# Attention stage of a gated cross-attention and mixture-of-experts kernel with two buffers for rows and split probabilities

**Profile.** The page is one execution under the profiler, slowest core; times in us unless marked ns, Lnnn a source line. Parts: engine busy times, 40 slices in busy tenths (PEclk is TensorE's granted clock), DMA queues, the critical chain, the costliest instruction groups (busy, mean ns, idle before and its releaser), DMA issues.

```text
span 353.0 us, 5513 instructions
## 1 busy us (share of the span) xinstructions
PE 323.3 (92%) x1566; PEld 236.0 (67%) x1566; DVE 191.5 (54%) x500; ACT 149.3 (42%) x266; POOL 175.4 (50%) x212
## 2 busy tenths in 40 slices
PE   3779999979979989999998998999999999999991
PEld 1264867856768845576775766777877778777860
DVE  2358556996699457776489357343244334433330
ACT  1664675256454355655482452232323232323220
POOL 2626773475277361744453436544644554455323
PEclk9989999989998969999999999999999999999996
DMA  6999647507952834275355463664766556655544
GB/s 196 394 412 427 269 146 278 234 0 210 407 220 63 263 133 142 45 170 90 62 100 110 65 119 62 120 98 83 123 119 100 101 106 118 102 99 104 88 59 59
DMA packets 22156, 53.82 MB, mean 152 GB/s; under 512 B 3856, under 2 KB 3888, under 8 KB 21232
## 3 DMA queue, kind: packets, MB, share of 16 engines
q0 software_dynamic: 8800, 20.64, 33.0%
q1 hardware_dynamic: 13328, 32.83, 25.3%
HBM read 33.74 MB, written 19.73 MB: 151 GB/s over the span
## 4 chain that ended last, share of the span: by engine, by line
PE 68%; DVE 12%; DMA 6%; issue 4%; ACT 4%; POOL 3%; SPq 1%; POOLq 1%; DVEq 1%; ACTq 0%
PE ps_e L1333 30%; PE ps_a L1358 6%; PE ps_a L1353 5%; PE ps_t L1237 4%; PE ps_a L1229 4%; PE ps_a L1361 4%; PE ps_e L1147 3%; PE ps_e L1343 2%; DMA rows_sb<-x_rows 2%; DMA xT_sb<-x_cols 2%; PE ps_a L1363 2%; PE ps_e L1229 2%; PE ps_e L1158 1%; DMA xn_dram<-rows_sb 1%; DVE hots L555 1%
## 5 line engine op out<-in xcount | busy, mean ns | idle before, releaser
L1094 POOL DMA_INDIRECT out<-plain_ops,slot_tok x39 | 64.2, 1645 | 85.1 <-ACT plain_ops L942 48.0
L690 DVE SCALAR_TENSOR_TENSOR plain_ops<-plain_ops,probs_xg,ps_e 128x256 f32<-128x256 f32 x39 | 18.7, 479 | 80.4 <-ACT plain_ops L936 78.5
L1078 POOL DMA_INDIRECT probs_xg<-xn_dram,slot_tok x39 | 41.2, 1057 | 24.0 <-issue 11.9
L936 ACT ACTIVATE plain_ops<-ps_e 128x256 f32<-128x256 f32 x39 | 14.9, 383 | 84.9 <-PE ps_e L1333 84.9
L942 ACT COPY plain_ops<-ps_a 128x512 f32<-128x512 f32 x39 | 22.9, 586 | 42.3 <-PE ps_a L1363 28.7
L1333 PE MATMUL ps_e<-w,split_ops 128*128 x137 | 38.2, 395 | 0.0
L1333 PE MATMUL ps_e<-w_hi,split_ops 128*128 x78 | 36.8, 480 | 0.0
L1333 PE MATMUL ps_e<-split_ops 128*128 x136 | 35.3, 338 | 0.0
L1229 PE MATMUL ps_a<-split_ops 128*128 128x512 f32 x96 | 29.7, 456 | 4.7 <-ACT split_ops L807 4.7
L1333 PEld LDWEIGHTS ps_e<-split_ops 128*128 128x128 f32 x136 | 25.7, 189 | 5.6 <-issue 1.2
L1358 PE MATMUL ps_a<-w,plain_ops 128*128 x52 | 26.8, 596 | 2.2 <-DVE before L702 2.2
(11 more groups left out here) (175 smaller groups left out, 650.8 us busy)
## 6 DMA issues: line engine op xcount, KB each, us to landing
w<-w SPq DMA_DIRECT2D x5, 2048.0 KB, 13.6
rows_sb<-x_rows SPq DMA_DIRECT2D x8, 512.0 KB, 4.8
xT_sb<-x_cols SPq DMA_DIRECT2D x4, 1024.0 KB, 7.7
out<-rows_sb SPq DMA_DIRECT2D x8, 512.0 KB, 3.0
xn_dram<-rows_sb SPq DMA_DIRECT2D x8, 512.0 KB, 5.1
plain_ops<-ctx_cols SPq DMA_DIRECT2D x4, 512.0 KB, 7.6
w<-w SPq DMA_DIRECT2D x2, 1024.0 KB, 10.1
probs_xg<-xn_dram,slot_tok POOLq DMA_INDIRECT x39, 4.2
```

The source lines that it names most:

```text
L1078: nc.gpsimd.indirect_dma_start(xg[:, buf, :], None, xn_dram[0:rows, :], bass.IndirectOffsetOnAxis(ap=slot_tok[:, j:j + 1], axis=0)).then_i ...
L1094: nc.gpsimd.indirect_dma_start(out[0:rows, :], bass.IndirectOffsetOnAxis(ap=slot_tok[:, j:j + 1], axis=0), y_sb[:, par, :], None, compute_ ...
```

**Starting point.**

| | before |
|---|---|
| median of 3 runs (lowest to highest) | 355.28 us (354.39 to 357.76) |
| the profiled execution, its own time | 354.79 us |
| its span | 353.0 us |
| TensorE busy | 323.3 us (92%) |
| VectorE busy | 191.5 us (54%) |
| ScalarE busy | 149.3 us (42%) |
| GpSimd busy | 175.4 us (50%) |
| TensorE in the chain that ended last | 68% |
| mean granted TensorE clock | 0.968 |

**Reference program.**

```python
def _L0_xattn_ref(teacher_logits, teacher_features, Wq, bq, Wk, bk):
    query = jnp.einsum('bnc,dc->bnd', teacher_features, Wq) + bq
    key = jnp.einsum('bnc,dc->bnd', teacher_features, Wk) + bk
    energy = jnp.einsum('bnd,bmd->bnm', query, key)
    attention = jax.nn.softmax(energy, axis=-1)
    return jnp.einsum('bln,bmn->blm', teacher_logits, attention)

def _L0_ffn_ref(hidden_states, Wg, W1, W2, W3, bias):
    x = hidden_states.reshape(-1, hidden_dim)
    routing_weights = jax.nn.sigmoid(x @ Wg.T)
    _, top_k_index = jax.lax.top_k(routing_weights + bias, 2)
    ...
    h1 = jnp.einsum('th,efh->tef', x, W1)
    h3 = jnp.einsum('th,efh->tef', x, W3)
    g = jax.nn.silu(h1) * h3 * expert_w[:, :, None]
    out = jnp.einsum('tef,ehf->th', g, W2)

x = x + jnp.tanh(g_xattn[0]) * _L0_xattn_ref(_layernorm(x, axis=-1), ctx_1024, ...)
x = x + jnp.tanh(g_ffn[0]) * _L0_ffn_ref(_layernorm(x, axis=-1), ...)
```

**Patch.**

- Rows (`x_bufs`), normalised rows (`xn_bufs`) and the first layer norm's small tensors have two buffers, by the batch's parity; the split probabilities too. The room comes from weight buffers that are filled later.
- Context, queries and keys of batch 1 have buffers of their own. Its projections are issued behind the first batch's energies, and VectorE copies them out.
- Nine matmuls on a zeroed tile run at the start (`WARMING`). On ScalarE the first keys are copied out ahead of the split of the transposed rows.
- In a step, TensorE transposes the next batch's probabilities ahead of the current batch's last tile of attention (`attend(b, 3)`), no longer behind it; the filling of the routing table moves a step later. VectorE does its work in a new order, and builds the column one-hots in two operations on all eight columns at once in place of eight.
- The loads of weights are spread otherwise; the second product's weights come in four pieces.
- `SPLIT_FROM` is (3, 5, 7, 10) in place of (0, 4, 6, 9). The split of the first tile of weights (`w13_high(0)`, `w13_low(0)`) moves from the first attention step into the expert stage.
- Steps are unrolled with constants.

```diff
-SPLIT_FROM = (0, 4, 6, 9)
+SPLIT_FROM = (3, 5, 7, 10)
+WARMING = 9
...
-        ctx_sb = ctx_sb.rearrange("p (k n) -> p k n", k=KC)
+        ctx_sb, qT, kT = ([plain, other, plain, plain] for plain, other in zip(
+            parts(plain_ops, KC * N, N, N), parts(w2_raw[1], KC * N, N, N)))
...
         rows_sb = sb("rows_sb", [P, 2 * T * N])
-        x_sb, xn = (rows_sb[:, i * T * N:(i + 1) * T * N].rearrange("p (t n) -> p t n", t=T) for i in range(2))
+        xn_even = sb("xn_even", [P, T * N])
+        x_bufs = [v.rearrange("p (t n) -> p t n", t=T) for v in (w2_raw[0][:, T * N:], rows_sb[:, 0:T * N])]
+        xn_bufs = [v.rearrange("p (t n) -> p t n", t=T) for v in (xn_even[:], rows_sb[:, T * N:])]
...
+        probsT_hi, probsT_lo = ([even, odd.rearrange("p (k n) -> p k n", k=KN)] for even, odd in (
+            (probsT_hi, w13_hi2[:, 0:KN * N]), (probsT_lo, w13_hi2[:, KN * N:])))
         rows_hi = rows_sb[:].bitcast(F32R)
...
-        ps_qk = [ps_e[2], ps_e[0]]
+        ps_qk = [[ps_a[1], ps_a[0]] if b == 1 else [ps_e[2], ps_e[0]] for b in range(NB)]
         ps_energy = [ps_e[2], ps_e[0], ps_e[1], ps_e[2]]
         ps_av = [ps_a[1], ps_a[0], ps_e[0], ps_e[1]]
         ps_av_last = [ps_a[1], ps_e[0], ps_e[1], ps_a[0]]
-        ps_pT = [ps_t[0][:], ps_t[1][:]] + [i[:].rearrange("p (t m) -> p t m", t=T) for i in (ps_a[0], ps_e[2])]
+        ps_pT = [[ps_t[0][:], ps_t[1][:]] + [i[:].rearrange("p (t m) -> p t m", t=T) for i in two]
+                 for two in [(ps_e[0], ps_e[1])] + [(ps_a[0], ps_e[2])] * (NB - 1)]
         ps_gt = ps_e[2][:, 0:F].rearrange("p (k m) -> p k m", k=KF)
         ps_logit = ps_r[:, 0:T * E].rearrange("p (t e) -> p t e", e=E)
         ps_cum = ps_r[:, 64:64 + T * E].rearrange("p (t e) -> p t e", e=E)
@@ -232,11 +239,11 @@
...
+            sp.wait_ge(k_done, 1)
+            own_wait()
+            load_ctx(2)
+            for h in range(2):
+                load_x(1, h)
+            sp.wait_ge(xT_lo_ready, T)
+            own_wait()
+            load_xT(1)
+            load_w13(0)
+            load_w13(1)
+
+            for h in range(2):
+                store_rows(0, h)
+            sp.wait_ge(xT_lo_ready, 2 * T)
+            own_wait()
+            load_xT(2)
+            store_norms(0, 0)
+            reload_x(2, 0)
+            sp.wait_ge(k_done, 3)
+            own_wait()
+            load_ctx(3)
+            store_norms(0, 1)
+            reload_x(2, 1)
+            load_w2(1, 1)
+            load_w13(2)
+
+            for h in range(2):
+                store_rows(1, h)
+            sp.wait_ge(xT_lo_ready, 3 * T)
+            own_wait()
+            load_xT(3)
+            for h in range(2):
+                store_norms(1, h)
+                reload_x(3, h)
+            load_w2(0, 0)
+            load_w13(3)
+            sp.wait_ge(e_done, 2 * T)
+            own_wait()
+            load_w2(1, 0)
+
+            for h in range(2):
+                store_rows(2, h)
+            for h in range(2):
+                store_norms(2, h)
+            for h in range(2):
+                sp.wait_ge(x2_stored[h], 16 * 3)
+            own_wait()
+            load_w2(0, 1)
+            for h in range(2):
+                store_rows(3, h)
+            for h in range(2):
+                store_norms(3, h)
 
...
+            def copy_qk(b):
+
+                dve.wait_ge(small_loaded, 48)
+                dve.wait_ge(q_done, b + 1)
+                nc.vector.tensor_scalar(qT[b], ps_qk[b][0][:], bqk_sb[:, 0:1], None, ALU.add)
+                dve.wait_ge(k_done, b + 1)
+                nc.vector.tensor_scalar(kT[b], ps_qk[b][1][:], bqk_sb[:, 1:2], None, ALU.add).then_inc(kT_ready, 1)
 
...
             def col_hots(b):
 
-                for k in range(TOPK):
-                    for t in range(T):
-                        last = nc.vector.tensor_scalar(col_hot[:, k, t, :], iota_f[:], pos_col[:, k, t:t + 1],
-                                                       val[:, k, t:t + 1], ALU.is_equal, ALU.mult)
-                last.then_inc(onehot_ready, 1)
+                def over_columns(tile):
+                    return tile[:].rearrange("p k t -> p (k t)").unsqueeze(2).broadcast_to([P, TOPK * T, P])
+
+                hot = col_hot[:].rearrange("p k t r -> p (k t) r")
...
-            def step(b, first, last):
-                steps[0] = 0
-                base[0] = BASE0 if first else BASE0 + FIRST + (b - 1) * FULL
-                if last:
-                    candidates(0)
-                if last:
-                    select(0)
+            def step(b):
+
                 norm1(b, 0)
-                if last:
-                    take_blocks(0)
-                    norm1(b, 1)
-                    for t in range(2):
-                        residual(b, t, last)
-                    norm2(b, 0)
-                    turn_low(0, 0)
-                    norm2(b, 1)
-                    residual(b, 2, last)
-                    residual(b, 3, last)
-                    return
-                if first:
-                    w13_low(0, 0)
-                    w13_low(0, 1)
+                norm1(b, 1)
+                if b > 1:
+                    add_table(b - 2)
                 top(b + 1, 0)
                 top(b + 1, 1)
                 inverse(b + 1, 0)
-                norm1(b, 1)
                 top(b + 1, 2)
                 inverse(b + 1, 1)
-                if not first:
+                inverse(b + 1, 2)
+                if b > 0:
                     compare(b - 1)
-                    choose(b - 1)
-                inverse(b + 1, 2)
                 top(b + 1, 3)
                 residual(b, 0)
                 inverse(b + 1, 3)
                 residual(b, 1)
-                if not first:
+                if b > 0:
+                    choose(b - 1)
+                norm2(b, 0)
+                norm2(b, 1)
+                if b > 0:
                     positions(b - 1)
-                    row_hots()
-                    col_hots(b - 1)
-                if first:
-                    norm2(b, 0)
-                    norm2(b, 1)
                 for j in range(KN):
                     probsT_low(b + 1, j)
-                if not first:
-                    norm2(b, 0)
                 residual(b, 2)
-                if not first:
-                    norm2(b, 1)
+                if b > 0:
+                    row_hots()
                 residual(b, 3)
+                if b > 0:
+                    col_hots(b - 1)
+                    route_weights(b - 1)
                 norm2(b, 2)
-                if not first:
-                    add_table(b - 1)
                 norm2(b, 3)
-                if not first:
-                    route_weights(b - 1)
-                assert steps[0] == (FIRST if first else FULL), steps[0]
-
-            FIRST = 2 + T
-            FULL = FIRST + 12 + 5
+
+            def last_step(b):
+                add_table(b - 2)
+                candidates(0)
+                norm1(b, 0)
+                select(0)
+                norm1(b, 1)
+                take_blocks(0)
+                for t in range(2):
+                    residual(b, t, True)
+                norm2(b, 0)
+                turn_low(0, 0)
+                norm2(b, 1)
+                residual(b, 2, True)
+                residual(b, 3, True)
+
             for i in range(T):
                 top(0, i)
                 if i > 0:
                     inverse(0, i - 1)
             inverse(0, T - 1)
+            copy_qk(1)
             for j in range(KN):
                 probsT_low(0, j)
-            batches(dve, step)
-            dve_steps_before_experts = base[0] + steps[0]
...
-            def step(b, first, last):
-                if not last:
+            def step(b):
+                if b > 0:
                     evacuate_q(b + 1)
-                if last:
-                    normalise(b - 1, 2, False)
-                    normalise(b - 1, 3, False)
-                if not first:
                     evacuate_xnT(b - 1, 0, 0)
-                if not last:
                     evacuate_k(b + 1)
-                if not first:
                     evacuate_xnT(b - 1, 1, 1)
-                if not first and not last:
-                    normalise(b - 1, 2, False)
-                    normalise(b - 1, 3, False)
-                if last:
+                    normalise(b - 1, 2)
+                    normalise(b - 1, 3)
+                    shift_rows(b, 0)
+                    shift_rows(b, 1)
                     evacuate_xnT(b - 1, 2, 0)
                     evacuate_xnT(b - 1, 3, 1)
+                exponentials(b + 1, 0)
+                exponentials(b + 1, 1)
+                if b > 0:
+                    router_exp(b - 1)
+                else:
                     shift_rows(b, 0)
-                    turn(0, 0)
-                    shift_rows(b, 1)
-                    router_exp(b - 1)
-                    return
-                exponentials(b + 1, 0)
-                if not first:
```

(181 more changed lines are left out.)

203 lines of the change are left out of this document (102 added, 101 removed).

**Predicted.** The prediction took TensorE to bound the kernel, losing time to waits and the lower clock behind them. Sum: 355.3 - 2.5 - 3.4 - 8.4 - 2 + 1.3 + 1 = 341.3 us, forecast as 341 us, range 333 to 350 us.

**Outcome.** Slower: a run takes 1.0% more time than it did.

The changed kernel is slower: 356.76 us median of 20 runs (355.16 to 359.27) against 353.34 us for the kernel before beside it. The ratio is 1.010, 95% interval 1.0079 to 1.012. A median here is that of all runs, while the ratios leave out runs in a slower state, over 1.5% above the fastest of the same kernel. The profiled execution of the kernel after took 358.76 us at a span of 356.7 us.

The account below looks back on a forecast made before the run.

Parts of the forecast that it names:

- The moved weight split and the later loads cost perhaps 1 us.: Costs: moving the first weight tile's split and loading weights later adds perhaps 1 us to the sum.
- both back in each of two steps, 8.4 us: Attention steps, around 75 us: 2.5 us of TensorE idling and 1.7 us of low clock return in each of two steps.
- 2 us more in the last step: Last attention step: a further gain, estimated at 2 us.
- 2.5 us from the keys copied out earlier: Start: first energies no longer wait for ScalarE's split of transposed rows, and warm matmuls quicken first projections; 2.5 us gained.
- 3.4 us from the moved projection: Start: batch 1's projections, 3.45 us on the path, move under the first softmax, where TensorE idles; 3.4 us gained.
- The plain float32 tiles, 1.3 us at 0.22 us each: First expert blocks: six tiles in plain float32, one more pass each at 0.22 us, cost 1.3 us.
- The strongest rival that the prediction had: VectorE's new order sets the pace, wide one-hots save nothing, late weights delay first experts: 358 us; slower by over 1%: 0.05.

Follow-up runs that it names:

- the mended kernel: Changed kernel with the first tile split for block 4, not 3, and batch 0's routing table added ahead of its step's last statistics: 347.21 us, ratio to before 0.984.

**Why the prediction was wrong.**

The prediction said faster, 341 us in a range of 333 to 350 us, with a chance of 0.05 for slower. It took 14 us off a kernel of 355.3 us. The changed kernel took 356.76 us, 1.0% and 3.4 us more than the 353.34 us that the kernel before took beside it.

**Main cause.** The change moved the split of the first tile of weights, two VectorE operations of 2.29 us each, out of the first attention step to the place where VectorE also makes batch 2's one-hots, under the third expert block. A copy of 0.42 us that TensorE needs stands behind them all. TensorE waits 2.98 us and then runs at 1.2 GHz for about 10 us. With the split one block later, a change of one number, the kernel took 351.46 us, 5.3 us less than changed and less than before. With this move made alone in the kernel before, it took 356.59 us, 3.6 us more. So this move is what turned the change into a loss. It is not the larger part of what the prediction missed: that lies in the attention stage, of which 16.3 us were expected (2.5 + 3.4 + 8.4 + 2) and 3.0 us were there when the first expert block was gated.

**The step that failed: "The moved weight split and the later loads cost perhaps 1 us."** The split was priced as an amount of work and not by the place in VectorE's queue where it lands. It cost 5.3 us. VectorE was busy for 54% of the whole kernel before, which looks like an engine with room; in that one block it had none. The move also made a gap elsewhere smaller: from the gating of block 4 (counted from 0) to the end the changed kernel needs 191.9 us (356.7 - 164.80) against 194.1 us before. Before, a gating product stood behind a part of the fourth tile's split and the last batch's row one-hots, and TensorE waited 1.36 us for it, until 187.93 us. The kernel before with the move alone needs 192.6 us, so most of these 2.2 us come with the move; the reason is read from the traces and was not tested by itself.

**The larger step that failed: "both back in each of two steps, 8.4 us", and "2 us more in the last step".** Here the prediction held that the reload of the rows, the serial chain's memory part, leaves TensorE idle, and that two buffers end this. The reload did leave the chain: from the projection of batch 2 to that of batch 3 it took 26.0 us (38.93 to 64.92) in place of 31.6 us. But that gain of 5.6 us, of which 0.9 us is only the table's products standing elsewhere, did not last, since VectorE's part of the same chain stayed and grew a wait of its own. TensorE's routing logits waited 4.31 us for VectorE's addition of the routing table, ran at half clock, and the lead fell from 14.1 to 5.8 us by the energies of batch 3. In the second of the two steps nothing came back: TensorE idled 2.20 us before and 2.21 us after, now for VectorE's one-hots. With the table added earlier the kernel took 354.28 us, 2.5 us less, and a new wait of 2.4 us came through GpSimd's queue. So an order was mended and the next link of the same chain was met. With this and the later split together the kernel took 347.21 us, 9.5 us less than changed. Even so its first expert block was gated only 5.1 us earlier than in the kernel before (128.64 and 133.71 us), where 16.3 us were expected.

**The start, 2.5 us from the keys copied out earlier and 3.4 us from the moved projection, was right in kind and too small:** the projection of batch 2 began 8.4 us earlier. The first energies began 3.3 us earlier (9.72 in place of 13.05 us). TensorE's granted clock was 1.00 all the way from 0 to 60 us, where before it was 0.85 between 20 and 30 us, a gain that the sum did not have.

**The plain float32 tiles, 1.3 us at 0.22 us each, were priced somewhat high.** In the second block four plain tiles took 3.43 us from the first product to the next transposition (131.48 to 134.91 us) where three plain tiles and a split one took 3.28 us before (134.52 to 137.80 us). That is 0.15 us a tile and 0.9 us for the six. The kernel with the later split has seven of them and is faster than the kernel before, so they are not what made the change a loss.

**The strongest rival that the prediction had** (VectorE sets the pace in its new order, its two wide one-hot operations last no less than the eight, and weights come late, for 358 us) was close in its time and in its engine. Its reasons were in part right. The order did it. Beside the attention of batch 1 the two wide operations for the column one-hots took 2.8 us (1.56 + 1.23) where the eight took 4.0 us, so they were shorter there; in the expert stage it was 2.45 us against 2.19 us. The row one-hots, themselves not altered, took 2.30 us in place of 1.22 us in the attention stage. No load of weights came last. The chance of 0.05 given to a slower time was far too small. Between 70 and 80 us of the kernel before, where TensorE idled 2.5 us, VectorE was busy 9.79 of 10 us; that should have been priced as the limit of the step.

**What stays open.** How the loss of lead between the energies of batch 3 and the first expert block (5.8 to 3.0 us) divides was not tried; most of it is the half clock that still held until about 83 us, as four energy products took 3.76 us there and 1.96 us before. Why the clock fell behind a wait of 2.98 us in the changed kernel and not behind one of 2.31 us in the kernel before with the moved split is open too, and with it why the move costs 3.6 us in one kernel and 5.3 us in the other. Whether VectorE's work alone sets the pace of the mended kernel's attention stage is argued from its chain and not tested by adding work to either engine. The room left to 341 us is 6.2 us (347.21 - 341). Stretches of low clock remain there: 0.83 from 70 to 90 us, and 0.80 to 0.86 from 100 to 130 us.

**What to carry to other kernels.**

Price moved work by the queue that it lands in: list what the engine already does in that block, and ask which small operation behind it somebody waits for. A double buffer takes only the memory link out of a serial chain; before counting on it, follow the chain through the engines' in-order queues and move the short operations that others need (a table's sum, a copy, a store that waits) to the front or to the side. A wait of some 3 us on TensorE can cost up to two or three times its length, since the clock behind it may be half: here one of 2.98 us went with 8.6 us over three blocks.

**What the runs showed of the hardware.**

**The same length of wait had different sequels in the clock.** In the changed kernel a wait of 2.98 us for the copy in the third expert block was followed by 1.2 GHz from about 152 to 163 us. A wait of the same 2.98 us at the same product, in the kernel whose only difference is that the routing table is added earlier, was followed by it only from about 149 to 152 us (window, length, PE, PEld, DVE, ACT, POOL, PEclk, DMA share, GB/s):

```profile
148.00:150.00 2.00, 1.74 (x3) 0.91 (x4) 0.72 (x3) 0.00 (x0) 0.99 (x1) 0.66 0.87 78
150.00:152.00 2.00, 2.00 (x6) 0.96 (x5) 0.00 (x0) 0.34 (x1) 0.00 (x0) 0.50 0.71 191
152.00:154.00 2.00, 2.00 (x19) 2.00 (x19) 0.27 (x2) 0.25 (x1) 0.92 (x1) 0.98 0.04 10
```

One of 2.31 us in the kernel before with the moved split was followed by none. Against kernels in which the split comes one block later, the three blocks around the wait took 8.6 us more in the first case (29.0 and 20.4 us) and 5.3 us more in the second (25.7 and 20.4 us); where the clock held, the step with the wait in it grew by 2.3 us (6.2 to 8.5 us). So the cost of one stall of 2 to 3 us was from 2.3 us to about 8 us. The Trainium skill, "TensorE: Matmul & The Clock Gate", Part 1, says that a clock gate passes only half of the pulses once the array has been idle, and 1.2 GHz is the level that these windows show.

**The same VectorE operation took nearly twice as long beside GpSimd's tensor work.** In the changed kernel the wide comparison for the row one-hots took 2.30 us at 64.24 us and 1.22 us in the expert stage, at 140.48 us. For the same batch in the kernel before it took 1.22 us, at 68.96 us, with nothing on GpSimd but operations on one or two columns. The GpSimd rows of the two stretches of the changed kernel:

```profile
61.62 6.05 POOL L1045 TENSOR_TENSOR split_ops<-xT_sb,split_ops 128x512 fp32r<-128x512 f32 x4
```

```profile
140.88 1.72 POOL L1117 DMA_INDIRECT probs_xg<-xn_dram,slot_tok  x1 [0.81 <-issue]
```

In the first, GpSimd subtracts the rounded rows all the while; in the second it only issues gathers. The Trainium skill, "GPSIMD Engine Reference", Specifications, states that GpSimd shares its SBUF interfaces with VectorE and contends with VectorE instructions that have two SBUF inputs; this comparison has two, and the trace agrees with 2.30 against 1.22 us. No run here took GpSimd's work away to prove it. It is one more way in which work moved without being changed gets another price.
